# Collecting the expert outputs inside the tile loop of a two-layer transformer kernel

## The edit

- The ring of token buffers grows from 8 (`XG`) to 24 (`XGR`, over `VA`), with a semaphore each. Gathers from the ninth on wait for `s_wk`, since `weights(1)` reads that memory.
- The 32 collecting gathers have buffers of their own (`CG`: 8 in weight memory, 24 in the token ring as it empties), so none waits for VectorE. They go by order, lowest slots first, all 8 chunks of an order in a row. Ahead of each order GpSimd loads from `TABS` how many stores of each of the four `Y` buffers must have landed, and waits for that. VectorE and TensorE work these counts out: maximum of `hi` over chunks (`tmax`), transpose, maximum, rounded up to four tiles.
- Shared blocks all stand in front of the loop: up 0 ahead of the output projection, 1 and 2 behind it, 3 behind the router, 4 to 6 behind the counts, 7 and the down chunks between the one-hots. ScalarE copies their result to `H`, and TensorE waits for that (`s_she`) before the loop. All products are GpSimd's. The second load of shared weights goes.
- `weights(1)` moves behind `tok_of`.
- `y_dram` is filled with zeros (8.4 MB) near the start; ScalarE waits for it before the first exponentials. The first token store goes ahead of the expert weights on SyncE.
- The tail goes by pairs of chunks: eight mixes alternating between the two, statistics, root on ScalarE. For the first three pairs ScalarE also normalises and GpSimd adds to `X`; the last pair is VectorE's.

```diff
-SHARED_AT = {OUT1 + TB: (0, 1), ROUTE + 1: (2,)}
-SILU_AT = {NORM6: (0, 1), ROUTED_EXP: (2,)}
-LATE = 6
...
+SHARED_AT = {OUT1: (0,), OUT1 + TB: (1, 2), ROUTE + 1: (3,)}
+SILU_AT = {NORM6: (0, 1), TURN3: (2,), ROUTED_EXP: (3,)}
 NSB = SH * HS // P
+UP_BANK = (0, 2, 4, 0, 2, 0, 2, 0)
+UP_AFTER = {3: 0, 4: 1, 5: 3, 6: 4, 7: 5}
+DOWN_BANK = (6, 4, 2, 3)
...
 MAGIC = 12582912.0
...
             "p (n c) -> p n c", n=NC)
+        XGR = [XG[:, r, :] for r in range(U)] + [vf[:, r * D:(r + 1) * D] for r in range(RING - U)]
+        wqf = wq_sb[:, :, :].rearrange("p k c -> p (k c)")
+        CG = [wqf[:, r * D:(r + 1) * D] for r in range(6)] + [wo_sb[:, r, :] for r in range(KT)] + \
+             [XGR[(NTILE - RING + r) % RING] for r in range(RING)]
...
+            sp.wait_ge(s_zero, 1)
+            sp.dma_start(y_dram.rearrange("(n p) d -> p n d", p=P),
+                         PR[:, 1, 0, 0:D].unsqueeze(1).broadcast_to([P, NTILE, D])).then_inc(s_zeroed, 16)
             sp.wait_ge(s_qkv, NT)
             sp.dma_start(wq_sb[:, :, :], wqkv1.rearrange("(k p) n -> p k n", p=P)).then_inc(s_w1, 16)
...
                     store(U * j + m, m, y_rows[bass.ds(j, 1), m].rearrange("a p d -> (a p) d"))
-            sp.wait_ge(s_gup, NTILE)
             for r in range(4):
                 sp.wait_ge(s_st[r], 16 * NTILE // 4)
-            sp.dma_start(WSGU[:, LATE - NSB:NSB, :], wsgu[LATE - NSB:NSB].rearrange("n p c -> p n c")).then_inc(s_ws2, 16)
...
+            for c in range(NT):
+                if c < NT - 2:
+                    sp.wait_ge(s_tfin, c + 1)
+                else:
+                    sp.wait_ge(s_tfin2, c - (NT - 2) + 1)
+                sp.dma_start(out[c * P:(c + 1) * P, :], X[:, c, :]).then_inc(s_out, 16)
+            sp.wait_ge(s_out, 16 * NT)
...
+            pool.memset(PR[:, 1, 0, 0:D], 0.0).then_inc(s_zero, 1)
...
-            for u in range(LEFT):
+            for u in range(2 * NSB):
                 shared_gate(u)
             for b in range(B):
                 pool.wait_ge(s_hd[b], 16)
             pool.wait_ge(s_idx, 1)
             for i in range(NTILE):
-                if i >= U:
-                    pool.wait_ge(s_tx, i - U + 1)
-                pool.indirect_dma_start(out=XG[:, i % U, :], out_offset=None, in_=h_dram,
+                if i == U:
+                    pool.wait_ge(s_wk, 1)
+                if i >= RING:
+                    pool.wait_ge(s_tx, i - RING + 1)
+                pool.indirect_dma_start(out=XGR[i % RING], out_offset=None, in_=h_dram,
                                         in_offset=bass.IndirectOffsetOnAxis(ap=tok_of[:, i:i + 1], axis=0)
-                                        ).then_inc(s_gx[i % U], 16)
-            pool.wait_ge(s_tx, NTILE)
-            for r in range(4):
-                pool.wait_ge(s_st[r], 16 * NTILE // 4)
-            for n in range(NC):
-                if n >= U:
-                    pool.wait_ge(s_mx, n - U + 1)
-                pool.indirect_dma_start(out=XG[:, n % U, :], out_offset=None, in_=y_dram,
+                                        ).then_inc(s_gx[i % RING], 16)
+            pool.wait_ge(s_last, 1)
+            for j in range(NC):
+                k, c = TOPK1 - 1 - j // NT, j % NT
+                if c == 0:
+                    _, stored = nc.values_load_multi_w_load_instructions(
+                        TABS[k:k + 1, 0:1], engines=[mybir.EngineType.Pool], min_val=16, max_val=16 * NTILE // 4,
+                        skip_runtime_bounds_check_because="a slot's tile is one of the tiles")
+                    for r in range(4):
+                        pool.wait_ge(s_st[r], stored[0])
+                    pool.tensor_tensor(unread[:, k:k + 1], unread[:, k:k + 1], unread[:, k:k + 1], ALU.add)
+                if j >= OWN:
+                    pool.wait_ge(s_tx, NTILE - RING + j - OWN + 1)
+                n = c * TOPK1 + k
+                pool.indirect_dma_start(out=CG[j], out_offset=None, in_=y_dram,
                                         in_offset=bass.IndirectOffsetOnAxis(ap=slotu[:, n:n + 1], axis=0)
-                                        ).then_inc(s_yg[n % U], 16)
+                                        ).then_inc(s_yg[c], 16)
+            for c in range(NT - 2):
+                pool.wait_ge(s_hn, c + 1)
+                pool.tensor_tensor(X[:, c, :], X[:, c, :], H[:, c, :], ALU.add).then_inc(s_tfin, 1)
         @block.tensor
...
+                if u in UP_AFTER:
+                    pe.wait_ge(s_sg, UP_AFTER[u] + 1)
...
+            def shared_down(c):
+                if c % TB == 0:
+                    pe.wait_ge(s_gt, NSB * (c // TB + 1))
+                for n in range(NSB):
+                    mm = pe.matmul(bank(DOWN_BANK[c // 2])[:, c % 2 * D:(c % 2 + 1) * D],
+                                   SACT[n][c // TB][:, c % TB * P:(c % TB + 1) * P], WSD[:, n, :],
+                                   start=(n == 0), stop=(n == NSB - 1))
+                if c % 2:
+                    mm.then_inc(s_sd, 1)
...
-            shared_up(3)
+            for u in (4, 5, 6):
+                shared_up(u)
             for n in range(NC):
+                if n == 6:
+                    pe.wait_ge(s_tmax, 1)
+                    pe.transpose(bank(7)[0:TOPK1, 2 * P:3 * P], tmax[:, :], ident[:, :]).then_inc(s_tmps, 1)
+                    shared_up(7)
+                if n == 18:
+                    for c in range(TB):
+                        shared_down(c)
+                if n == 26:
+                    for c in range(TB, NT):
+                        shared_down(c)
                 if n == 9:
                     pe.wait_ge(s_ediag, 1)
                     pe.matmul(bank(7)[:, P:2 * P], onesb[:, :], ediag[:, :], start=True, stop=True).then_inc(s_eps, 1)
...
+            pe.wait_ge(s_she, NT // 2)
...
+            for g in range(NT // 2):
+                t = slice(2 * g, 2 * g + 2)
+                sc.wait_ge(s_tvar, g + 1)
+                root(mv[:, t, 1], rstd[:, t], eps_sb[:, 0:1], s_trstd)
+                if g < NT // 2 - 1:
+                    settle()
+                    for c in (2 * g, 2 * g + 1):
+                        did(sc.activation(nb[:, c:c + 1], nmean[:, c:c + 1], ACT.Copy, scale=rstd[:, c:c + 1]))
+                    settle()
+                    for c in (2 * g, 2 * g + 1):
+                        did(sc.activation(H[:, c, :], H[:, c, :], ACT.Identity, bias=nb[:, c:c + 1], scale=rstd[:, c:c + 1]), s_hn)
...
                         did(dv.tensor_tensor(MK[:, t, :], PRDB[b][:, :, 0, :], PRDB[b][:, :, 1, :], ALU.add), s_oh)
-                if step == ROUTED_EXP:
...
+                    did(dv.tensor_reduce(tmax[:, :], hi[:, :].rearrange("p (t k) -> p k t", k=TOPK1), AX.X, ALU.max), s_tmax)
                 if n == 3:
...
-            def shared_gate(u):
-                sact = SACT[u % NSB][u // NSB]
-                dv.wait_ge(s_sg, u + 1)
-                did(dv.tensor_tensor(sact, sact, (RA, RB)[u % 2][:, :], ALU.mult), s_gt2)
-            for u in range(LEFT, LATE):
-                shared_gate(u)
+            dv.wait_ge(s_tmps, 1)
+            did(dv.tensor_reduce(tlast[:, :], bank(7)[0:TOPK1, 2 * P:3 * P], AX.X, ALU.max))
+            settle()
+            did(dv.tensor_scalar(tlast[:, :], tlast[:, :], 1.5, 0.25, ALU.add, ALU.mult))
+            settle()
+            did(dv.tensor_scalar(tlast[:, :], tlast[:, :], MAGIC, None, ALU.add))
+            settle()
+            did(dv.tensor_scalar(TABS[:, :], tlast[:, :], -MAGIC, 16.0, ALU.add, ALU.mult), s_last)
+            dv.wait_ge(s_rex, B)
+            weights(B - 1)
+            settle()
...
+            dv.wait_ge(s_she, NT // 2)
+            for g in range(NT // 2):
+                pair = (2 * g, 2 * g + 1)
+                for q in range(TOPK1):
+                    for c in pair:
+                        n = c * TOPK1 + TOPK1 - 1 - q
+                        if q == 0:
+                            dv.wait_ge(s_yg[c], 16 * TOPK1)
+                        else:
+                            dv.wait_ge(s_mx, 2 * (TOPK1 * g + q) + c % 2 - 1)
+                        did(dv.scalar_tensor_tensor(out=H[:, c, :], in0=CG[q * NT + c], scalar=wk[:, n:n + 1], in1=H[:, c, :],
+                                                    op0=ALU.mult, op1=ALU.add), s_mx)
+                for c in pair:
+                    dv.wait_ge(s_mx, 2 * TOPK1 * g + 2 * TOPK1 - 1 + c % 2)
+                    did(dv.bn_stats(st[:, c, :], H[:, c, :]))
+                settle()
+                for c in pair:
+                    did(dv.bn_aggr(mv[:, c, :], st[:, c, :]))
+                settle()
+                did(dv.tensor_scalar(nmean[:, 2 * g:2 * g + 2], mv[:, 2 * g:2 * g + 2, 0], -1.0, None, ALU.mult), s_tvar)
+            dv.wait_ge(s_trstd, NT // 2)
+            for c in (NT - 2, NT - 1):
```

124 lines of the change are left out of this document (39 added, 85 removed).

## What the kernel has to compute

```python
logits = flat @ router_w                       # 1024 tokens
_, topk_idx = jax.lax.top_k(logits + router_bias, 4)
...                                            # scores of the four, divided by their sum -> comb
routed = einsum('ne,nef,efd->nd', comb, silu(flat @ wg) * (flat @ wu), wd)
shared = einsum('nsh,shd->nd', silu(flat @ swg) * (flat @ swu), swd)
out = routed + shared
```

## Where the time went without the edit

| what | value |
|---|---|
| median of 3 runs | 650.36 us (649.77 to 654.11) |
| time of the profiled execution | 648.67 us |
| its span, first to last instruction | 646.9 us |
| mean granted TensorE clock | 0.811 of full speed |
| busy: PE, DVE, ACT, POOL | 467.8, 341.4, 234.8, 179.5 us |
| HBM read, written | 31.83, 10.49 MB |

### Profiler output for the unedited kernel

One profiled execution on the slowest core, in us unless ns is written; L12 is line 12 of the kernel. 1 busy time (PEld: TensorE's weight loads), 2 busy tenths in 40 slices (PEclk: granted clock), 3 DMA queues, 4 the chain that ended last, 5 costly groups with the idle time before them and its releaser, 6 DMA issues.

```text
span 646.9 us, 8796 instructions
## 1 busy us (share of the span) xinstructions
PE 467.8 (72%) x2581; PEld 296.1 (46%) x2581; DVE 341.4 (53%) x1150; ACT 234.8 (36%) x473; POOL 179.5 (28%) x275
## 2 busy tenths in 40 slices
PE   1876759888786377779376868676669999999410
PEld 1433334433442245326245524443348888886300
DVE  5376684555434672523536136149726766663545
ACT  2222134332554164544235645342033443430215
POOL 5111012211232031321002322111165555504751
PEclk9897765555987598986868877878599999999775
DMA  6000010000000000000000300499035555533332
GB/s 201 16 2 1 8 42 0 2 1 1 0 1 2 0 2 0 17 2 0 1 0 1 99 0 2 152 390 302 7 91 158 163 161 163 163 98 123 105 103 68
DMA packets 29766, 42.82 MB, mean 66 GB/s; under 512 B 3616, under 2 KB 21024, under 8 KB 29728
## 3 DMA queue, kind: packets, MB, share of 16 engines
q1 hardware_dynamic: 25120, 29.74, 13.5%
q0 software_dynamic: 4608, 12.59, 7.4%
HBM read 31.83 MB, written 10.49 MB: 65 GB/s over the span
## 4 chain that ended last, share of the span: by engine, by line
PE 55%; DVE 21%; ACT 8%; issue 7%; POOL 5%; another core or an unknown queue 2%; DMA 2%; SPq 0%; DVEq 0%; ACTq 0%; POOLq 0%
PE PSUM L657 10%; PE PSUM L957 8%; PE PSUM L601 5%; PE PSUM L630 5%; PE PSUM L947 4%; PE PSUM L782 3%; PE PSUM L671 3%; DVE st L1236 2%; POOL QP L583 2%; PE PSUM L938 2%; PE PSUM L607 2%; DVE H L1246 2%; PE PSUM L594 2%; PE PSUM L818 1%
## 5 line engine op out<-in xcount | busy, mean ns | idle before, releaser
L1047 ACT ACTIVATE PR<-PSUM 128x1024 f32<-128x1024 f32 (+1 forms) x96 | 82.1, 880 | 83.1 <-PE PSUM L671 82.8
L536 POOL TENSOR_SCALAR_AFFINE_SELECT PR<-PR 128x256 f32<-128x256 f32 x128 | 52.9, 428 | 177.1 <-ACT PR L1047 176.4
L1317 DVE CUSTOM_DVE_ANT_0 XN<-PSUM,XN 128x128 f32<-128x128 f32 (+3 forms) x128 | 58.1, 489 | 48.4 <-PE PSUM L630 48.1
L573 POOL DMA_INDIRECT QP<-tokens,tok_of x64 | 60.8, 950 | 56.1 <-PE PSUM L938 24.1
L657 PE MATMUL PSUM<-PR,VA 128*32 128x256 f32 (+3 forms) x512 | 60.1, 566 | 12.1 <-DVE XT L1366 9.7
L957 PE MATMUL PSUM<-arena,QP 128*128 x256 | 66.0, 380 | 3.5 <-ACT QP L1196 3.5
L671 PE MATMUL PSUM<-QT,KTr 32*128 32x384 f32 (+7 forms) x256 | 53.0, 450 | 12.8 <-ACT PR L1047 10.2
L630 PE MATMUL PSUM<-KTr,QT 32*128 32x128 f32 (+3 forms) x128 | 43.4, 536 | 14.6 <-DVE mx L1317 14.2
L957 PEld LDWEIGHTS PSUM<-arena,QP 128*128 128x128 f32 x256 | 48.2, 190 | 10.6 <-issue 4.2
L404 POOL TENSOR_TENSOR QP<-QK,QP 128x128 f32<-128x128 f32 (+1 forms) x16 | 9.5, 591 | 148.2 <-ACT QP L397 80.2
L601 PE MATMUL PSUM<-wq_sb,XT 128*128 128x512 f32 x64 | 40.7, 771 | 6.6 <-DVE QK L1298 4.0
(11 more groups left out here) (238 smaller groups left out, 821.9 us busy)
## 6 DMA issues: line engine op xcount, KB each, us to landing
arena<-in_wgu SPq DMA_DIRECT2D x4, 2048.0 KB, 15.7
expert_outputs<-QP SPq DMA_DIRECT2D x64, 128.0 KB
arena<-in_wd SPq DMA_DIRECT2D x2, 2048.0 KB, 16.6
wq_sb<-in_wqkv SPq DMA_DIRECT2D x2, 768.0 KB, 5.4
X<-in_x SPq DMA_DIRECT2D x2, 512.0 KB, 4.6
QP<-in_wsgu SPq DMA_DIRECT2D x1, 1024.0 KB, 5.4
tokens<-XN SPq DMA_DIRECT2D x2, 512.0 KB, 12.8
QP<-tokens,tok_of POOLq DMA_INDIRECT x64
```

The lines of the kernel that those rows point to most:

```text
L536: ins = pool.affine_select(diag, diag, [[0, 2], [1, P]], ALU.is_ge, 0.0, base=0, channel_multiplier=-1)
L573: pool.indirect_dma_start(out=XG[:, i % U, :], out_offset=None, in_=h_dram, in_offset=bass.IndirectOffsetOnAxis(ap=tok_of[:, i:i + 1], axis=0)
L1047: did(sc.activation(PR[:, n % PSLOTS, 2 * half:2 * half + 2, 0:WIDTH[chunk]], PSUM[:, 2 * half:2 * half + 2, 0:WIDTH[chunk]], ACT.Exp, sca ...
L1317: did(dv.tensor_tensor_reduce(MSK[m % 2][:, 0:nk], o[:, 0:nk], MASKQ[:, S - nk:S], op0=ALU.add, op1=ALU.max, scale=1.0, scalar=NEG, accum_ ...
```

## On the chip

Change in run time: -4.0%.

The changed kernel takes 630.62 us (median of 4 runs, 624.6 to 637.5) against 651.42 us for the kernel before beside it (4 runs, 649.77 to 654.11). The ratio of comparable runs is 0.960, 95% interval 0.953 to 0.966: about 26 us less by the ratio, 20.8 us by the medians, where 21.9 were forecast. The forecast time was 628.5 us, the range 616 to 640.

A forecast was written before the change was run, and what follows sets the result against it. TensorE was taken to bound the tile loop, with a serial tail of 62 us behind it. +4.3 us ahead of the loop and -26.2 behind it gave -21.9, so 650.4 became 628.5 us, range 616 to 640.

The forecast's parts named there:

- Up block 0 in the idle gap: Shared up block 0 in TensorE's 3.03 us idle time before the output projection: everything behind it -1.3 us.
- The sum between counts and one-hots: TensorE's up blocks, down chunks and small matmuls from token counts to last one-hot: 31.6 us, VectorE no longer late.
- One-hots to first transpose: First gather starts 1.7 us after the one-hots, is read 3.4 us later: 5.1 us; loop shifts +4.3, bounds +2 to +13.
- The loop: Tile loop keeps its instructions and pace, 1.62 us a tile; last Y copied +4.3 us later, at 589.0.
- The fill: Zero fill of 8.4 MB near the start: 24 us, costed at nothing under a cover of 52 us.
- Start of collecting: First collecting gather at about 557 us, once tile 39 is stored, 32 us before the loop ends.
- Rival 2: Collecting does not overlap the loop; gathers start at 592.8, span 662, slower, 665 us; chance 0.02.
- The pace of collecting: GpSimd needs 11.6 us per order: 10.0 for eight gathers, 1.5 for a register load, 0.1 for an add.
- Mixing and end: Tail: four pairs of 5.3 us, 21.2; then root 1.9, last two chunks 1.8, store 2.1; end at 625.0.
- rival 1: VectorE's 10.66 us wait for down chunks moves in front of the loop: 635 to 640 us; chance 0.15.
- Rival 3: TensorE at half clock in front of the loop: the 31.6 us cost as much again, median 660; chance 0.03.
- Rival 4: VectorE and GpSimd share a port: each of 32 tail gathers waits out a mix, 15 us, 643 us; chance 0.05.

The follow-up runs named there:

- quarter_downs: const_waits with three of the four products of every shared down chunk left out; 619.88 us, ratio 0.959 to the kernel before.
- half_products: const_waits with GpSimd's products of up blocks 4 to 7 cut to 128 of 512 columns; 620.62 us, ratio 0.968 to before.
- downs_split: const_waits with shared down chunks 0 to 3 directly behind up block 7 and 4 to 7 behind the last one-hot; 614.83 us, ratio 0.959.
- wait_all: const_waits with each order waiting for the stores of all 64 tiles; 667.48 us, ratio 1.022 to the kernel before.
- chunk_major: As chunk_all, but the single wait is for tile 47 (192 stores per count); 638.32 us, ratio 0.981 to the kernel before.
- chunk_all: const_waits with the collecting gathers going chunk by chunk behind one wait for the stores of all 64 tiles; 659.9 us.
- const_waits: Changed kernel with the four store counts written as constants in place of the values loaded from TABS; 632.83 us, ratio 0.971 to before.
- split_half: downs_split with GpSimd's products of up blocks 4 to 7 cut to 128 of 512 columns; 621.68 us, ratio 0.964 to before.

## Review

### Why the prediction was right

**Up block 0 in the idle gap: right.** -1.3 was forecast. The output projection took 3.62 us (3.5 counted) and the counts stand 454.5 - 12.2 = 442.3, against 443.8: -1.5.

**The sum between counts and one-hots: mis-sized.** 31.6 us was forecast, 34.5 measured. It was the shape of the sum that held: quarter_downs took out 10.3 us for 10.6 of matmuls. Without most of the collision half_products shows 30.1, so the step that failed is the sentence that VectorE "is no longer late": TensorE waited 1.23 us for a single one-hot (the row at 472.17 above), and the last one was built at 478.4 - 12.2 = 466.2 us, not 462. I had weighed the port that VectorE and GpSimd share, but only for gathers in the tail.

**One-hots to first transpose: mis-sized.** 5.1 us forecast from the end of the last one-hot, 5.5 measured; the first gather takes 1.94 us beside VectorE's L1527, where it took 1.12. Together with the term above +7.5 us at the first transpose, inside the bounds of +2 to +13.

**The loop: right in pace, wrong in its start.** 1.62 us a tile, as said, but I took its length over from before. It is 1.3 us shorter (107.9 against 109.2), mainly by two things that nearly cancel: the stop of 3.10 us in before's trace, which nothing in after repeats, and the first steps at half clock, worth 2.2 us by downs_split. The last Y comes 602.64 - 584.23 - 12.2 = 6.2 us later; +4.3 was forecast.

**The fill: right.** 8192 KB land in 26.1 us, the first exponentials start at 93.3 us, as before (93.5).

**Start of collecting: right.** 32 us ahead of the end of the last Y copy was forecast and 31.3 measured, with the waits fulfilled before GpSimd came to them. Rival 2 was built as wait_all. Its trace is 211.6 - 203.1 - 1.5 = 7.0 us longer than before's, 653.9 us on the footing on which the prediction gave 662: slower, as said, but 8 us less, since an order takes 10.1 us and not 11.6 and the first mix follows the last order sooner.

**The pace of collecting: mis-sized, to the good.** 11.6 us an order was forecast, of which 1.5 for a register load that no row showed on GpSimd. It is 10.1; the low bound of 0 was the truth. The three orders give back 4.6 us and the load ahead of the last one 1.6. Another 1.3 come from a misreading of the kernel: the first mix waits for the rows of chunk 0 alone, not of both chunks. Less 0.7 us of lead and 0.2 of latency, the first mix comes 2.5 us behind the end of the last Y copy instead of 9.0.

**Mixing and end.** 21.2 us forecast, 19.5 measured; root and last two chunks 3.7 and 3.8. The last store: 2.1 forecast, 4.3 measured (628.81 to 633.1). In sum the way from the end of the last Y copy to the end is 30.0 us instead of 36.0. The last Y copy comes 1.9 us later than forecast, so the trace ends 4.1 us earlier than forecast, at 633.1 - 12.2 = 620.9 instead of 625.0.

**What was luck.** The span that was built up row by row, 625.0 us on before's footing, held to 4.1 us, with a late head and a short tail partly cancelling. The gain of 21.9 us is another matter. It was taken against a trace with two stops of 13.8 us together, and then subtracted from a median whose runs, by the estimate above, lack most of that and lose as much in their first 424 us instead. That 628.5 and 630.62 lie so near is owed to this, and to a median that falls between two runs of 624.6 and 626.38 us and two of 634.87 and 637.5. The low bound of the range, moreover, adds 2 us to the span where the forecast adds 3.5.

**The rivals.** The wait of 10.66 us (rival 1) did not come back: ScalarE's copies of the down chunks start every 3.5 to 3.8 us and wait for matmuls alone. Rival 3, half clock in front of the loop, was given 3% at 31.6 us; in small it did occur, about 1.4 us at the down chunks and 2.2 at the loop's start. Rival 4, the port, did not hold in the tail as priced: gathers beside mixes take 1.15 us instead of 0.95,

```profile
605.71 1.15 POOL L624 DMA_INDIRECT VA<-expert_outputs,slotu  x1 [0.30 <-issue]
...
607.16 1.13 POOL L624 DMA_INDIRECT VA<-expert_outputs,slotu  x1 [0.30 <-issue]
```

0.2 us each and a handful of them. It held in the head, where nobody had looked for it.

**What stays open.** The last store takes 4.3 us in all kernels that collect by order, and 2.5 us in chunk_major and chunk_all (634.99 to 637.5, 658.45 to 660.9), though the same two stores are issued at the same spacing and in after hardly any data moves in the last 3 us of the span (22 and 8 GB/s from 630 and 631 us on, after 208). No run separates its cause. Nor is the 10.66 us wait of before explained; whether the change removed it, or only that one execution of before had it, would need a second trace of before. The collision was narrowed by width of the product alone; the products were not tried on another engine.

The best version of the study is downs_split, 9.9 us under const_waits from the counts on. split_half says that some 1.7 us more would be there if GpSimd's products did not stand in VectorE's way.

### What to carry to other kernels

A serial tail of gathers is best moved under the loop as a whole, and what it takes is knowing the last producer of each piece: here no row lies behind tile 47 of 64, which brings most of the overlap, sorted slots add 4.5 us, and without the buffers that let the gathering engine finish its other work half of it would be lost. Before work is moved in front of a loop, look at what the loop's first input costs in latency, and lay just that much of the work behind the instruction that starts it: more delays the loop, less leaves TensorE idle, and in all eight traces here with 5.5 to 5.8 us of it the loop then began at half clock. An engine that is "no longer late" by a sum of its own durations must be checked for a neighbour at the same port.

### What was not expected of the hardware

- VectorE's f16 one-hots (0.30 us alone) stood until the end of a GpSimd product of two SBUF tiles, 1.29 and 1.36 us beside 1.26 in after, 1.28 to 1.37 in all eight further kernels with full products; with products of a quarter the width (0.45 to 0.49 us) no one-hot of half_products took over 0.50. The Trainium skill ("SBUF — State Buffer", section "SBUF: two separate sides") says that whoever starts first of a VectorE operation in a two-port mode and a GpSimd operation holds the shared pair for its whole length and the other waits; the ends above agree to 0.04 us. The order fits in the first pair (462.86 and 462.87); in the second the one-hot's record begins 0.06 us before the product's and still it was the one-hot that waited, and no run shows in which mode VectorE ran. It is the same rule that I had set aside because of the gathers.
- The register load on GpSimd and four waits already fulfilled fit between two gathers (571.41 to 571.75, with the small add).
- Behind 5.53 us without work TensorE was granted 0.50 for the first 5.3 us of the loop (494.7 to 500.0), and behind waits of 0.16 to 1.23 us between small matmuls (470.0 to 473.3) it ran its next eight records in 3.2 us instead of 1.8.
